# Writing out a looped kernel group by group, and moving the gate and up weight division from VectorE in the first group to GpSimd ahead of it

## What was changed

The loop goes: all twenty bodies are written out on every engine. The four slices of gate and up weights are loaded at the start, ahead of `wout`, the router's weights and the down weights, each into a place of its own that is not yet in use (`hid`, two parts of `pr`, one of `dbx`), each with its own semaphore. GpSimd divides them with the same copy and subtraction ahead of its first `dbx`; the divisions leave VectorE's list. `wout` counts on the other semaphore, so waits change.

```diff
-        wgu_in = sem("wgu_in")
+        wgu_in = [sem(f"wgu_in{n}") for n in range(2 * KD)]
...
+        slack = pr[:].rearrange("p k n t -> p (k n t)")
+        staged = (hid[:], slack[:, 0:FEAT], slack[:, FEAT:2 * FEAT],
+                  dbx[:].rearrange("p r n t -> p (r n t)")[:, 0:FEAT])
...
-        def run(eng, body):
-
-            for n in (-2, -1, 0, 1, 2):
-                body(Group(n), n % 2)
-            with eng.Fori(0, (NG - 6) // 2) as it:
-                body(Group(3, it), 1)
-                body(Group(4, it), 0)
-            for n in range(NG - 3, NG + 2):
+        def run(body):
+
+            for n in range(-2, NG + 2):
                 body(Group(n), n % 2)
...
             def load_weights():
 
-                for dst, src in ((wd1, w_d1), (wbc, w_bc), (wd2, w_d2), (bd2, b_d2), (amat, a_log),
-                                 (wdd, w_dd), (wout, w_out)):
+                for dst, src in ((wd1, w_d1), (wbc, w_bc), (wd2, w_d2), (bd2, b_d2), (amat, a_log), (wdd, w_dd)):
                     sp.dma_start(dst[:], src).then_inc(w_in, 16)
-                for dst, src in ((wrt, w_router), (lower, tri)):
+                for n in range(2 * KD):
+                    sp.dma_start(staged[n], (w_gate, w_up)[n // KD][:, n % KD, :]).then_inc(wgu_in[n], 16)
+                for dst, src in ((wout, w_out), (wrt, w_router), (lower, tri)):
                     sp.dma_start(dst[:], src).then_inc(wf_in, 16)
...
-            def load_gates(a, b):
-
-                for n in range(a, b):
-                    if n:
-                        sp.wait_ge(wgu_part, 2 * n)
-                    sp.dma_start(hid[:], (w_gate, w_up)[n // KD][:, n % KD, :]).then_inc(wgu_in, 16)
-
...
-                if g.it is None and g.base == 0:
-                    load_gates(0, KD)
...
-                if g.it is None and g.base == 0:
-                    load_gates(KD, 2 * KD)
...
-            run(pool, body)
+            def split_weights(n):
+
+                whi, wlo = ((wgh, wgl), (wuh, wul))[n // KD]
+                pool.wait_ge(wgu_in[n], 16)
+                nc.gpsimd.tensor_copy(whi[:, n % KD, :], staged[n]).then_inc(wgu_part, 1)
+                pool.wait_ge(wgu_part, 2 * n + 1)
+                nc.gpsimd.tensor_tensor(wlo[:, n % KD, :], staged[n], whi[:, n % KD, :].bitcast(F32),
+                                        ALU.subtract).then_inc(wgu_part, 1)
+
+            for n in range(2 * KD):
+                split_weights(n)
+            pool.wait_ge(wgu_part, 4 * KD)
+            run(body)
...
             def negate_a():
 
-                dve.wait_ge(w_in, 16 * 7)
+                dve.wait_ge(wf_in, 16 * 5)
                 ts(wout[:], wout[:], 0.5, None, ALU.mult).then_inc(prep_wout, 1)
...
-                def split_weights(n):
-
-                    if g.it is None and g.base == 0:
-                        whi, wlo = ((wgh, wgl), (wuh, wul))[n // KD]
-                        dve.wait_ge(wgu_in, 16 * (n + 1))
-                        nc.vector.tensor_copy(whi[:, n % KD, :], hid[:]).then_inc(wgu_part, 1)
-                        dve.wait_ge(wgu_part, 2 * n + 1)
-                        tt(wlo[:, n % KD, :], hid[:], whi[:, n % KD, :].bitcast(F32),
-                           ALU.subtract).then_inc(wgu_part, 1)
-
...
-                    (3, "S", lambda: split_weights(0)),
...
-                    (6, "S", lambda: split_weights(1)),
...
-                    (20, "S", lambda: split_weights(2)),
...
-                    (26, "S", lambda: (split_weights(3), weigh(25))),
+                    (26, "S", lambda: weigh(25)),
```

More of the change, by code:

```diff
@@ L427, in body @@
                     sp.dma_start(rows_e, ob[:]).then_inc(out_st, 16)
-            run(sp, body)
+            run(body)
             sp.wait_ge(out_st, 16 * NG)
@@ L487, in d1 @@
                         if g.it is None and g.base == -1:
-                            pe.wait_ge(w_in, 16 * 7)
+                            pe.wait_ge(w_in, 16 * 6)
                         pe.wait_ge(xa_done, q.count(2, 2))
@@ L522, in out_proj @@
                         if g.it is None and g.base == 1:
-                            pe.wait_ge(wf_in, 16 * 4)
+                            pe.wait_ge(wf_in, 16 * 5)
                             pe.wait_ge(wgu_part, 4 * KD)
@@ L694, in _ @@
             pe.wait_ge(w0_in, 16 * 5)
-            run(pe, body)
+            run(body)
         @block.scalar
@@ L711, in exp_alog @@
                     if g.it is None and g.base == -1:
-                        act.wait_ge(w_in, 16 * 7)
+                        act.wait_ge(w_in, 16 * 6)
                         af(amat[:], amat[:], ACT.Exp).then_inc(prep_act, 1)
@@ L950, in body @@
                 at(2 * SLOTS)
-            run(act, body)
+            run(body)
         @block.gpsimd
@@ L1304, in body @@
                 at(2 * SLOTS)
-            run(dve, body)
+            run(body)
 _OUT = (16, 256, 256)
```

## What the kernel has to compute

```python
# L0_attn: D = 256, E = 512, N = 16 states
x = resid * rsqrt(mean(resid**2, -1) + eps) * norm_w
skip, x = x @ W_skip.T, x @ W_in.T
x = silu(causal_conv(x, conv_w, 4 taps) + conv_b)
delta = softplus(x @ W_d1.T @ W_d2.T + b_d2)
Bt, Ct = x @ W_Bm.T, x @ W_Cm.T
# over 256 tokens, for each of 512 channels and 16 states
h = exp(delta_t * A) * h + (delta_t * x_t) * B_t
y_t = sum_n h * C_t
y = (y + x * W_D) * silu(skip)
x = layernorm(2 * resid + y @ W_out.T)
# L0_ffn: 8 experts of 176 and a shared one of 352: 1760 hidden columns
combine = top2(softmax(x @ gate_w.T)), renormalised
h = silu(x @ w_gate) * (x @ w_up)
out = layernorm(x + (combine * h) @ w_down + sigmoid(x @ shgate_w) * shared)
```

## Baseline

| what | value |
|---|---|
| time, median of 3 (lowest to highest) | 1335.18 us (1332.1 to 1335.34) |
| the profiled execution: its own time, span | 1333.43 us, 1331.5 us |
| busy PE, DVE, ACT, POOL | 1191.0, 1156.4, 1020.1, 1119.7 us |
| share of the chain that ended last: POOL, issue, PE, DVE, ACT | 41%, 27%, 15%, 10%, 5% |
| POOL: 256 products `dbx` (L970), 416 products with C (L980) | 614.4 us (2400 ns each), 530.0 us (1296 ns each) |
| POOL idle ahead of the first `dbx` (ended by DVE, L1059) | 49.6 us |
| POOL idle ahead of products with C (ended by DVE, L1215) | 71.7 us |
| gate and up weight loads | 4, 880 KB each |

### One profiled run, no edit

How to read it: one execution, slowest core, us unless ns; L and a number is a source line. 1 busy time by engine, 2 the same in 40 slices (tenths; PEclk the granted TensorE clock), 3 DMA queues, 4 the chain that set the end, 5 groups by cost and what they waited for, 6 DMA issues and landing times.

```text
span 1331.5 us, 23996 instructions
## 1 busy us (share of the span) xinstructions
PE 1191.0 (89%) x7104; PEld 1037.5 (78%) x7104; DVE 1156.4 (87%) x1967; ACT 1020.1 (77%) x2295; POOL 1119.7 (84%) x676
## 2 busy tenths in 40 slices
PE   2555679999999999989998999989999999998987
PEld 1343568989897888879897989879898889887876
DVE  1588889999999899989999899989999999998532
ACT  4563778888989698878988798878989897877332
POOL 0396999999999899979999899989999999999200
PEclk9666789999999999999999999999999999998979
DMA  4421304040402112040403112040404021220000
GB/s 140 154 71 52 119 2 135 6 139 10 134 19 94 61 54 100 14 140 1 144 9 109 46 59 95 26 129 1 144 9 130 23 89 56 66 80 9 8 5 12
DMA packets 36782, 89.64 MB, mean 67 GB/s; under 512 B 4416, under 2 KB 19232, under 8 KB 36512
## 3 DMA queue, kind: packets, MB, share of 16 engines
q1 hardware_dynamic: 35920, 86.83, 20.0%
q10 hardware_dynamic: 720, 1.13, 0.2%
HBM read 83.22 MB, written 4.72 MB: 66 GB/s over the span
## 4 chain that ended last, share of the span: by engine, by line
POOL 41%; issue 27%; PE 15%; DVE 10%; ACT 5%; POOLq 0%; DMA 0%; ACTq 0%; DVEq 0%
POOL pr L980 24%; POOL dbx L970 17%; DVE pr L1215 3%; PE ups L563 3%; PE ops L602 3%; PE gps L563 3%; PE yT L439 2%; DVE dA L1215 1%; ACT dA L832 1%; PE work L492 1%; PE work L497 1%; PE ups L439 1%; DVE work L1030 1%; DVE hid L1156 1%; PE work L467 1%
## 5 line engine op out<-in xcount | busy, mean ns | idle before, releaser
L970 POOL TENSOR_TENSOR dbx<-dx,Bb 128x1024 f32<-128x1024 f32 x256 | 614.4, 2400 | 51.3 <-DVE dx L1059 49.6
L980 POOL TENSOR_TENSOR pr<-pr,Cb 128x512 f32<-128x512 f32 x416 | 530.0, 1296 | 71.7 <-DVE pr L1215 71.7
L832 ACT ACTIVATE dA<-dlt,amat 128x256 f32<-128x256 f32 x1024 | 446.5, 473 | 113.7 <-DVE pr L1227 76.0
L1215 DVE TENSOR_TENSOR_SCAN pr<-dA,dbx 128x512 f32<-128x512 f32 x416 | 496.8, 1212 | 24.5 <-POOL dbx L970 14.9
L439 PE MATMUL yT<-idn,pr 128*128 128x128 f32 x2048 | 311.4, 283 | 37.8 <-POOL pr L980 27.5
L439 PEld LDWEIGHTS yT<-idn,pr 128*128 128x128 f32 x2048 | 253.6, 146 | 77.2 <-POOL pr L980 41.1
L602 PE MATMUL ops<-wdn,hT 128*128 128x256 f32 (+1 forms) x896 | 236.7, 382 | 0.0
L602 PEld LDWEIGHTS ops<-wdn,hT 128*128 128x128 f32 (+1 forms) x896 | 154.7, 191 | 11.3
L1156 DVE SCALAR_TENSOR_TENSOR hid<-ups,comb,hid 128x176 f32<-128x176 f32 (+1 forms) x288 | 108.5, 414 | 37.7 <-PE ups L563 35.3
L563 PE MATMUL ups<-wuh,x1Th 128*128 128x352 f32 x320 | 120.2, 376 | 21.0 <-ACT hT L878 8.2
L563 PE MATMUL gps<-wgh,x1Th 128*128 128x352 f32 x320 | 125.0, 391 | 4.4 <-DVE hid L1144 4.4
(11 more groups left out here) (115 smaller groups left out, 2003.6 us busy)
## 6 DMA issues: line engine op xcount, KB each, us to landing
Bb<-bc_scratch SPq DMA_DIRECT2D x64, 512.0 KB, 4.8
Cb<-bc_scratch SPq DMA_DIRECT2D x64, 512.0 KB, 4.0
xr<-resid_dram SPq DMA_DIRECT2D x16, 256.0 KB, 2.7
x<-resid_dram SPq DMA_DIRECT2D x16, 256.0 KB, 2.7
out_dram<-ob SPq DMA_DIRECT2D x16, 256.0 KB, 4.1
hid<-w_gate_dram SPq DMA_DIRECT2D x2, 880.0 KB, 8.4
hid<-w_up_dram SPq DMA_DIRECT2D x2, 880.0 KB, 4.6
wdn<-w_down_dram SPq DMA_DIRECT2D x1, 1664.0 KB, 9.1
```

What stands on the lines that cost most here:

```text
L832: ins = af(dA[m][:, n, :], dlt[:, par, j, :], ACT.Exp, scale=amat[:, j, ns:ns + 1])
L970: nc.gpsimd.tensor_tensor(dbx[:, c % DRING], dx[:, gpar, j, :].unsqueeze(1).broadcast_to([P, QUAD, L]), Bb[:, qd * QUAD:(qd + 1) * QUAD, : ...
L980: nc.gpsimd.tensor_tensor(pr[:, k % PR], pr[:, k % PR], Cb[:, n:n + 2, :], ALU.mult)\
L1215: nc.vector.tensor_tensor_scan(states, decays, dbx[:, c % DRING, n:n + 2, :].rearrange("p n t -> p (n t)"), 0.0, mul, add)\
```

## On the chip

The edit saved 1.5% of the run time.

The changed kernel takes 1313.06 us (median of four, 1311.79 to 1314.71) against 1334.05 us, a ratio of 0.9845 with a 95% interval of 0.9825 to 0.9864: a fall of 1.6%, clear of the noise. The profiled execution's span falls from 1331.5 to 1311.7 us, by 19.8 us. From the page of the kernel after: its span, the busy times, and POOL's two kinds of product (out<-in, count, busy and mean time, idle time just before with what ended it).

What follows compares the result with a forecast made beforehand. GpSimd was taken to set the pace from first scan to last. Back edges -18, divisions -16 and late rows +8 summed to -26 us, giving 1309 us, 8 in 10 between 1299 and 1318; faster 0.95, same 0.02, slower 0.03.

Steps and rivals of the forecast that it cites:

- GpSimd sets the pace: First scan to last: GpSimd idles little beyond 2.3 us a group, so what goes counts if GpSimd waited for it.
- Group 0 loses about 16 us to the divisions among VectorE's scans: Group 0, first to last product with C: 80.0 us against 63.4 settled; 16.6 laid to eight divisions, 16 us taken off.
- 63.4 us for a group in the steady middle of the run: Settled group, first to last product with C: 63.4 us, from a 72.0 us period and 8.6 us between groups.
- The copy and subtraction on GpSimd: Start of GpSimd: subtraction about 4.1 us, copy no more, 28 to 33 us in all, within 49.6 us idle.
- GpSimd several times slower: Divisions at the start: 20 us a slice, first scan 40 us late or more, about 1342 us; slower given 0.03.
- still dividing when delta is ready: Start of group 0: GpSimd's divisions still running when delta is ready, some 1315 us; no chance given.
- The four back edges of the loop: Loop's back edges: last products 76.7 us apart against 72.0 inside an iteration; 4 x 4.5 = 18 us go.
- Written out, they should cost what the inner seam does: Between groups: written-out back edges cost the same as the step inside an iteration, 72.0 us, so about 18 us go.
- The weights loaded at once bring the second group's rows late: Start: 3.6 MB ahead of group 1's rows, 10 us at 358 GB/s; first scan moves 8 us; without it 1301 us.

## Looking back

### Why the prediction was right in direction and range, and where it missed

The main cause, in two parts that add within the noise: waits at the loop's back edges, and divisions among the scans of the first group. With the loop alone written out the kernel fell by 12.9 us (1334.47 to 1321.61 us); with the loads and divisions alone moved it fell by 8.1 us (to 1326.33 us); together it fell by 21.0 us (1334.05 to 1313.06 us). The intervals of the first two are some 8 and 4 us to either side. The forecast was 1309 us, between 1299 and 1318.

1. GpSimd sets the pace, so a wait of GpSimd that goes is time gained: right for the kernel before. Its idle time ahead of its products with C fell by 24.2 us, of which a later start took 6.9 us back, and the span fell by 19.8 us. After the change it no longer sets the pace alone: it has 16% of the chain that ended last instead of 41%, TensorE 35% and VectorE 27%, and with the loop alone written out GpSimd's share was 15% already.

2. Group 0 loses about 16 us to the divisions among VectorE's scans: right, a little small. From its first to its last product with C, group 0 took 80.04 us before and 61.62 us after, 18.4 us less. Of that, 12.2 us were waits for scans and 6.2 us products that took longer, so the divisions did both that was said of them: they held up the scans and slowed GpSimd. The sum had subtracted 63.4 us for a group in the steady middle of the run; group 0 took less than that in the end; what these 1.8 us are was not sought. It was the divisions' place, not the engine: with the same early division done by VectorE ahead of its first convolution, group 0 took 61.5 us as well. The copy and subtraction on GpSimd were put at up to 8.2 us a slice; they took 1.65 and 3.90 us, and ended by 33.2 us, ahead of the first product of delta*x and B at 56.9 us. So neither of the forecast's rivals here came about, GpSimd several times slower or still dividing when delta is ready, though the time of the latter, 1315 us, is near the measured one.

3. The four back edges of the loop (its jumps back from the second body to the first) cost about 18 us: right, 17.9 us by the distances of the groups on either side of them (76.2 to 76.7 us against 72.02 inside an iteration). At each, ScalarE and TensorE stood idle for nothing that the profile shows, 4.87 us and 2.83 us at one of them. The Trainium skill, "Runtime: NRT & Kernel Launch", section "Instruction fetch mechanics", says that a taken branch breaks the sequential prefetch and can stall until the target has been fetched. The trace agrees: at each of the four back edges its DMA record has one transfer marked "instruction" in TensorE's idle time and three in ScalarE's (727.98 to 730.81 us and 731.32 to 736.19 us at the edge just named); 72 us earlier, at the step inside the iteration, the same 8.2 us have one instead of four. What each engine was waiting for is not recorded. With the divisions moved and the loop kept, the four edges cost 22.1 us.

4. "Written out, they should cost what the inner seam does", the step from one group to the next inside an iteration: this step failed. It took the 72.0 us between groups inside the loop for the pace of written-out groups, and these stand 72.57 us apart. Groups 2 to 15 so gained 11.8 us and not 17.9. The cause is on ScalarE: at one decay of each group the activation table has just been changed for a square root, so a table load of 1283 ns stands ahead of the exponential. In the written-out code the wait for a scan stands ahead of that load, and the load began up to 1.1 us late in all sixteen groups; in the loop the load did not wait for the scan. With the decay's two waits merely in the other order, so that the one ahead of the load was long over, the written-out kernel's groups stood 72.07 us apart and it took 1304.38 us, 8.7 us less than the change (the two were timed beside different runs of the kernel before: ratios 0.9766 and 0.9845). The trace before had the sign of it: six groups of sixteen, those outside the loop, had a wait ahead of this table load.

5. The weights loaded at once bring the second group's rows late, and the first scan with them, by about 8 us: right, 6.9 us. The rows came 7.6 us later and not 10, with loads at 422 GB/s between 8 and 12 us where the sum had taken 358. ScalarE waited 9.88 us for the rows, with its next work for the first group behind that wait. With the rows loaded ahead of those weights the first product came at 59.84 us, as before the change, and the kernel took 1307.52 us.

6. Not in the sum: group 1 took 75.53 us from group 0's last products to its own instead of 71.46, 4.1 us more. In the profile the granted clock of TensorE was lower there, in a stretch in which it was busy without a pause, as these windows show (columns: stretch, length, busy PE, PEld, DVE, ACT, POOL, granted clock, DMA share, GB/s; first the kernel before, then the changed one, each from 26 us ahead of group 1's last products):

```profile
185.53:191.53 6.00, 6.00 (x40) 6.00 (x40) 5.66 (x10) 4.35 (x11) 6.00 (x5) 0.75 0.00 0
191.53:197.53 6.00, 6.00 (x33) 4.14 (x33) 4.55 (x8) 2.72 (x10) 6.00 (x5) 1.00 0.00 0
```

```profile
178.04:184.04 6.00, 6.00 (x26) 5.73 (x27) 2.98 (x6) 2.24 (x7) 6.00 (x4) 0.50 0.00 0
184.04:190.04 6.00, 6.00 (x28) 3.95 (x27) 3.06 (x6) 2.56 (x9) 6.00 (x5) 0.85 0.00 0
```

The first window is at 0.50, TensorE's lower level of 1.2 GHz, where the kernel before had 0.75, and in it VectorE worked 2.98 us instead of 5.66. In these windows and just behind them its waits for TensorE's router products and for a transposed block of the scan's result lasted 3.02 and 3.37 us; the same two waits lasted 0.55 and 0.39 us before the change. The profiles with the rows loaded first, with the waits swapped and with VectorE dividing early have the same 75.5 us; the one with the divisions moved and the loop kept, whose first five bodies are those of the changed kernel, has 71.1 us with the clock as before, 0.75 and 1.00. So the 4 us go with the clock and not with the divisions, by one profile of each; what made it rise later was not tried.

So the sum missed by two terms of about 6 and 4 us on the slower side. On the other it had 2.4 us too little for group 0 and 1.1 us too much for the start, and the kernel before itself came out 1.1 us lower than the 1335.18 us that the sum began with. Together that leads from 1309 to about 1315 us; measured were 1313.06. That the forecast came within 4 us is in part luck: misses of 10 us to one side met some 4.6 us to the other.

### What to carry to other kernels

A loop's back edge costs what the bounding engine waits for there, here 4.5 us each (5.5 us with the divisions moved); but compare the body's pace in the loop with its pace in the written-out ends of the same trace before counting on the difference, since the code around waits is not the same in both. Where an activation has two waits and a table load ahead of it, put them so that the one that is over first stands ahead of the load, and look at the idle time ahead of the load. One-time work among the steady stages belongs into the idle time of the start, on an engine that has no link of the start's chain behind it, and its loads behind those that the chain waits for.

### What the runs showed of the hardware that was not expected

The copy of 1760 columns took VectorE 1.07 us when it divided at the start, where GpSimd had nothing to do, and 6.85 us once in group 0 of the kernel before, from 102.69 us. GpSimd had products one after the other until 108.61 us there, and the copy ended 0.93 us after them, as if it had got through only then. The Trainium skill, "SBUF — State Buffer", section "Who interferes with whom", says that copies on VectorE in a mode with two ports and GpSimd's instructions lock each other out for a whole instruction; this trace agrees in that the copy ended only once GpSimd paused, but its wait spanned three GpSimd products and not one, and no run here shows which mode the copy ran in. The delay goes the other way too: five products of GpSimd in group 0 lay beside a division and took longer, one of 1024 columns 4.09 us instead of 2.4, and three of the four subtractions there took 2.94 to 4.03 us instead of 1.99. On GpSimd the same copy took 1.65 us and the subtraction 3.90 us, against 1.07 and 1.99 us on VectorE undisturbed.
